# A buffer of shifted input copies dropped; 1x1 products in two 64-row tiles

### What is the reference?

```python
x = x + spectral_conv(_gn(x), w1, w2)        # rfft2, 2 x 32x32 modes mixed over channels, irfft2
n = _gn(x)                                   # normalised for each image and channel
q = conv2d(conv2d(n, q_w, 0), q_dw, 1, groups=c)         # 1x1, then 3x3 depthwise
kv = conv2d(conv2d(n, kv_w, 0), kv_dw, 3, groups=2 * c)  # 1x1, then 7x7 depthwise
k, v = (kv[:, :c], kv[:, c:])
out = ifft2(fft2(patch8x8(q)) * fft2(patch8x8(k))).real  # on 8x8 patches
out = layernorm_over_channels(unpatch(out)) * ln_w + ln_b
x = x + conv2d(out * v, proj_w, 0) + proj_b
```

### What does the change do?

`xs` is dropped. `xh` and `xl` become padded buffers of their own, with 128 partitions: 4 row quarters x 32 channels, 40 rows each (32 of their own and 8 that belong to the neighbours, the edges). The edges are copied from the neighbouring partitions by VectorE for image 0 and by GpSimd for image 1, and the DMAs into `xs` go. A matmul now takes 64 of the partitions, two row quarters, against weights `w_hi` or `w_lo` that are laid out block-diagonally, so that its 96 columns are 48 channels for each of the two quarters. Each pair of windows takes three such matmuls that accumulate (xh w_hi, xh w_lo, xl w_hi), and the two halves of the partitions (`side`) work in turn into two banks: 408 matmuls of 96 columns for each pass in place of 272 of 48 columns. There are still 28 fills of 480 float32 columns (the last ones shorter). The load of `T`'s v channels is cut in four and issued later, and the loads of image 1's x move ahead. Tap fills 11, 13 and 15 are copied by VectorE, not ScalarE. The diff is cut of new semaphore names, buffer declarations of the weights, loops whose count becomes `ROUNDS`, and wait counts.

```diff
@@ -62,7 +62,7 @@
 PAD = TAP // 2
 WR = 16
 TILES = PB + 1
-XR = PS * (RB - 1) + WR
+XR = HQ + WR - PS
 C16 = C // 2
@@ -73,9 +73,11 @@
 GC = 3 * C // G
 assert GC == 4 * CI[0] == 4 * CI[1] + C
 NCH = G * GC
-WIN = RB * TILES
-PER = BANK // GC
-FILLS = -(-WIN // PER)
+WIN = RB // HL * TILES
+PER = BANK // (2 * GC)
+ROUNDS = -(-WIN // PER)
+FILLS = 2 * ROUNDS
+WBD = 2 * NCH
 TURN_BANK = (6, 4)
@@ -98,10 +100,6 @@
-XS_LOADS = [4 if hl < HL // 2 else 3 for hl in range(HL)]
-XS_LAST = [min(HL - 1, (PS * ((min(PER * r + PER, WIN) - 1) // TILES) + WR - 1 - PAD) // HQ) for r in range(FILLS)]
-XS_GROUP = [[hl for hl in range(HL) if (XS_LAST[r - 1] if r else -1) < hl <= XS_LAST[r]] for r in range(FILLS)]
-
 RING = 3
 W16 = 64.0
@@ -118,6 +116,7 @@
 BY_BATCH = ("x", "x_by_row")
 XH_SPLIT, XL_SPLIT = 6, 12
 OUT_PARTS = 4
+V_LOADS = (1, 2, 3, 4)
 SCALED_ON_ACT = 6
 WARM = {"mix": 8, "turn": 8}
 X_HALVES = 4
@@ -132,8 +131,8 @@
 T_FILLS = 2 * PP // FILL_N
 BASIS_FILLS = 4
 FIRST_T, EARLY_T, XH_T, ROWS_T = 2, BASIS_FILLS, BASIS_FILLS + 2, 2 * BASIS_FILLS
-T_DVE = [1]
-FILL_W = [int(n) for n in np.cumsum([0, 2 * C, 1, NCH])]
+T_DVE = [1, 11, 13, 15]
+FILL_W = [int(n) for n in np.cumsum([0, 2 * C, 1, WBD])]
 T_ACT = [f for f in range(T_FILLS) if f not in T_DVE]
...
@@ -275,10 +275,9 @@
         turning = ExitStack()
         XCs = sb(turning, "XCs", [P, M1 // 4, 4, C])
         turning.close()
-        fill_sb = sb(early, "fill_sb", [2 * TAPS, FILL_W[-1] + 7])
-        tq, tapscale_sb, wf_rows = (fill_sb[:, a:z] for a, z in zip(FILL_W, FILL_W[1:]))
-        wf = wf_rows[0:3 * C]
-        sb(early, "gap0", [P, M1 // 4 * 4 * C - 168])
+        fill_sb = sb(early, "fill_sb", [P, FILL_W[-1] + 7])
+        tq, tapscale_sb, wf = (fill_sb[0:rows, a:z] for rows, a, z in zip((2 * TAPS, 2 * TAPS, P), FILL_W, FILL_W[1:]))
+        sb(early, "gap0", [P, M1 // 4 * 4 * C - FILL_W[-1] - 7])
         fh_sb = sb(early, "fh_sb", [P, 2 * NKY])
         gw_sb = sb(early, "gw_sb", [P, 4 * KX])
         ones_sb = sb(early, "ones_sb", [P, 1])
@@ -315,18 +314,14 @@
         T = sb(ctx, "T", [P, NCH, 2, PP])
         xk = sb(ctx, "xk", [P, GC, RB, TILES])
-        xs = sb(ctx, "xs", [3 * C, TILES, XR, PS], F16)
+        xh = sb(ctx, "xh", [P, TILES, XR, PS], F16)
+        xl = sb(ctx, "xl", [P, TILES, XR, PS], F16)
+        sb(ctx, "gap5", [P, TILES * PS // 2 * (PS * (RB - 1) + WR - 2 * XR)])
         x1 = [sb(ctx, f"x1_{i}", [P, PIX]) for i in range(B)]
-        halves = ExitStack()
-        xl = sb(halves, "xl", [P, TILES, HQ, PS], F16)
-        sb(halves, "gap3", [P, 8 * BANK - TILES * HQ * PS // 2])
-        xh = sb(halves, "xh", [P, TILES, HQ, PS], F16)
-        halves.close()
-
         qks = sb(ctx, "qks", [P, 4 * RING, BANK])
-        sb(ctx, "xh_tail", [P, 8 * BANK + TILES * HQ * PS // 2 - 4 * RING * BANK])
+        sb(ctx, "gap6", [P, 8 * BANK + TILES * HQ * PS // 2 - 4 * RING * BANK])
         QQ, KS = ([[qks[:, 4 * i + 2 * k + e] for i in range(RING)] for e in range(2)] for k in range(2))
...
@@ -432,12 +426,20 @@
             src = x1[i][:, :].rearrange("p (r w) -> p r w", w=W)
             n, h = PS - PAD, XH_SPLIT
+            t = t[:, :, PAD:PAD + HQ, :]
             return ([(t[:, 0, :, PAD:PS], src[:, :, 0:n])] +
                     [(t[:, a:z, :, :].rearrange("p t r c -> p r t c"),
                       src[:, :, PS * a - PAD:PS * z - PAD].rearrange("p r (t c) -> p r t c", c=PS))
                      for a, z in ((1, h), (h, XL_SPLIT), (XL_SPLIT, PB))] +
                     [(t[:, PB, :, 0:PAD], src[:, :, W - PAD:W])])
+        def edges(t):
+
+
+            above = [(slice(2 * C, 4 * C), slice(0, 2 * C)), (slice(C, 2 * C), slice(2 * C, 3 * C))]
+            return ([(t[to, :, 0:PAD, :], t[frm, :, HQ:HQ + PAD, :]) for to, frm in above] +
+                    [(t[to, :, PAD + HQ:XR, :], t[frm, :, PAD:PAD + XR - PAD - HQ, :]) for frm, to in above])
+
         def x1_part(i, j):
             return x1[i][:, 2 * BANK * j:2 * BANK * (j + 1)].rearrange("p (r s w) -> p s r w", s=2, w=W)
@@ -494,34 +496,6 @@
             sp.wait_ge(s1_filled, 4)
             sp.dma_start(Y[:, :, :], spectra.rearrange("j q m e -> (j q m) e")).then_inc(y_in, 16)
-
-        def sp_xs(sp, b, d):
-
-
-            if d:
-                sp.wait_ge(pw_filled, b * (G * FILLS) + G * FILLS * d)
-            def load(s, src, a, z, hl):
-                sp.dma_start(xs[s * C:(s + 1) * C, a:z, PAD + hl * HQ:PAD + (hl + 1) * HQ, :],
-                             src[GROUP[hl] * C:(GROUP[hl] + 1) * C, a:z, :, :]).then_inc(xs_in[hl], 16)
-
-            first, n, twice = HL // 2, b * 2 + 2 * d, (2,) if d else ()
-            sp.wait_ge(xh_made, n + 1)
-            for hl in range(first):
-                load(0, xh, 0, XH_SPLIT, hl)
-            sp.wait_ge(xh_made, n + 2)
-            for hl in range(first):
-                load(0, xh, XH_SPLIT, TILES, hl)
-                for s in twice:
-                    load(s, xh, 0, TILES, hl)
-            for hl in range(first, HL):
-                for s in (0, *twice):
-                    load(s, xh, 0, TILES, hl)
-            sp.wait_ge(xl_made, b + d + 1)
-            if b + d > 0:
-                sp.wait_ge(xl_made_pool, b + d)
-            sp.wait_ge(pads_zero, n + 2)
-            for hl in range(HL):
-                load(1, xl, 0, TILES, hl)
         def sp_body(sp, b, last):
@@ -538,8 +512,11 @@
                 for e in range(2):
                     own, other = 64 * e, 64 - 64 * e
                     sp.dma_start(QQ[e][i][other:other + 64], QQ[e][i][own:own + 64]).then_inc(swapped[i], 16)
-            if not last:
-                sp_xs(sp, b, 1)
+                if not last and u in V_LOADS:
+                    ch = C // len(V_LOADS)
+                    k = ch * V_LOADS.index(u)
+                    sp.dma_start(T[:, 2 * C + k:2 * C + k + ch, :, :], toep_v[:, 2 * PP * k:2 * PP * (k + ch)].rearrange(
+                        "p (c t n) -> p c t n", c=ch, t=2)).then_inc(toep_in, 16)
             settle(sp)
             size = PIX // OUT_PARTS
             for q in range(OUT_PARTS - last):
@@ -611,16 +588,9 @@
             sp.wait_ge(basis_in[1], 16)
             load_basis(sp, 3)
             sp.wait_ge(joined, 2 * CHUNKS)
-            for h, landed in enumerate((y_in, basis_in[2])):
+            for h, landed in enumerate((y_in, basis_in[2], basis_in[3], x1_in[1][0])):
                 sp.wait_ge(landed, 16)
                 sp_x(sp, 1, h)
-
-
-            sp.wait_ge(xs_zero, 2)
-            sp_xs(sp, 0, 0)
-            for h in range(X_HALVES // 2, X_HALVES):
-                sp_x(sp, 1, h)
-            sp.dma_start(T[:, 2 * C:3 * C, :, :], toep_v.rearrange("p (c t n) -> p c t n", c=C, t=2)).then_inc(toep_in, 16)
             sp_body(sp, 0, False)
             sp_body(sp, B - 1, True)
@@ -629,16 +599,26 @@
             pool.wait_ge(gn_chain, n * GN_LINKS - 1)
             nc.gpsimd.tensor_tensor(gst[:, 7:8], gst[:, 9:10], mhalf[:, 0:1], ALU.pow).then_inc(gn_std, 1)
-        def pool_pads(pool, n):
-
-            settle(pool)
-            pool.wait_ge(gn_sums, n)
-            for t, last_unit in ((xh, UNITS - 3), (xl, UNITS - 1)):
-                if n > 1:
-                    pool.wait_ge(inv_filled, (n - 2) * UNITS + last_unit + 1)
-                nc.gpsimd.memset(t[:, 0, :, 0:PAD], 0.0)
-                nc.gpsimd.memset(t[:, PB, :, PAD:PS], 0.0).then_inc(pads_zero, 1)
-
+        def pool_zero(pool):
+
+            for t in (xh, xl):
+                for part in (t[:, 0, :, 0:PAD], t[:, PB, :, PAD:PS]):
+                    nc.gpsimd.memset(part, 0.0).then_inc(edges_zero, 1)
+            pool.wait_ge(edges_zero, 4)
+            for t in (xh, xl):
+                for part in (t[0:C, :, 0:PAD, :], t[3 * C:4 * C, :, PAD + HQ:XR, :]):
+                    nc.gpsimd.memset(part, 0.0).then_inc(edges_zero, 1)
+            pool.wait_ge(edges_zero, 8)
+
+        def pool_edges(pool):
+
+
+            pool.wait_ge(xh_made, 4)
+            pool.wait_ge(xl_made, 2)
+            pool.wait_ge(xl_made_pool, 1)
+            for n, (to, frm) in enumerate(edges(xh) + edges(xl)):
+                nc.gpsimd.tensor_copy(to, frm).then_inc(edges_pool, 1)
+                pool.wait_ge(edges_pool, n + 1)
         def pool_xl(pool, i):
...
@@ -693,19 +673,17 @@
             pool.wait_ge(tq_chain, 3)
             pool.wait_ge(w16_chain, 3)
-            nc.gpsimd.memset(xs[:, :, 0:PAD, :], 0.0).then_inc(xs_zero, 1)
-            nc.gpsimd.memset(xs[:, :, PAD + H:XR, :], 0.0).then_inc(xs_zero, 1)
+            pool_zero(pool)
             pool.wait_ge(consts_in, 16 * NCONST)
             for scaled in (lnw_sb, lnb_sb):
                 nc.gpsimd.tensor_scalar(scaled[:, :], scaled[:, :], 1.0 / W16, None, ALU.mult).then_inc(ln_scaled, 1)
-            pool_pads(pool, 1)
             pool_gn(pool, 1)
             pool_residual(pool, 1)
             pool_gn(pool, 2)
-            pool_pads(pool, 2)
             pool_layernorm(pool, 0)
```

(163 more changed lines are left out.)

### What did one profiled run look like?

One profiled execution on the slowest core, in us unless ns is written; L12 is line 12 of the kernel. 1 busy time (PEld: TensorE's weight loads), 2 busy tenths in 40 slices (PEclk: granted clock), 3 DMA queues, 4 the chain that ended last, 5 costly groups with the idle time before them and its releaser, 6 DMA issues.

```text
span 324.0 us, 9283 instructions; the slowest of 8 cores (317.5 to 324.0 us)
## 1 busy us (share of the span) xinstructions
PE 286.1 (88%) x4044; PEld 213.2 (66%) x4044; DVE 176.0 (54%) x334; ACT 179.7 (55%) x344; POOL 29.5 (9%) x44
## 2 busy tenths in 40 slices
PE   0988986999888877699999999998899998999983
PEld 1938664887687876666556766666776658656662
DVE  0678130345407694516158935997831358477945
ACT  1455354421356985537777678165656779541741
POOL 5000000111210104000000000230031000000200
PEclk9976886888888686668888999999999999999999
DMA  6999999962447599513244034915905541220006
GB/s 162 329 329 359 344 339 323 349 182 85 146 112 226 181 162 243 243 38 90 72 99 99 4 85 95 207 20 109 294 7 136 120 98 37 63 69 2 0 8 254
DMA packets 25383, 49.56 MB, mean 153 GB/s; under 512 B 3158, under 2 KB 15160, under 8 KB 23168
## 3 DMA queue, kind: packets, MB, share of 16 engines
q1 hardware_dynamic: 24584, 48.60, 52.2%
q10 hardware_dynamic: 504, 0.25, 0.3%
q0 software_dynamic: 256, 0.13, 0.2%
HBM read 30.29 MB, written 4.72 MB: 108 GB/s over the span
## 4 chain that ended last, share of the span: by engine, by line
PE 65%; DVE 14%; ACT 7%; issue 6%; DMA 5%; SPq 1%; POOL 0%; ACTq 0%; DVEq 0%; POOLq 0%
PE bank L850 24%; PE bank L840 7%; PE bank L1073 6%; PE bank L911 4%; ACT xk L1261 3%; PE bank L1096 3%; DMA rotate_sb<-in_rotate 3%; PE bank L735 3%; PE bank L1112 3%; PE bank L993 3%; PE bank L977 3%; PE bank L798 2%; DMA xs<-xl 2%; PE bank L748 2%; DVE o_sb L1670 2%
## 5 line engine op out<-in xcount | busy, mean ns | idle before, releaser
L850 PE MATMUL bank<-xk,T 128*64 128x256 f32 x768 | 103.1, 423 | 2.4 <-ACT xk L1261 2.4
L850 PEld LDWEIGHTS bank<-xk,T 128*64 128x64 f32 x768 | 63.2, 143 | 40.8 <-issue 9.6
L1307 ACT ACTIVATE qks<-bank 64x512 f32<-64x512 f32 x64 | 37.9, 592 | 31.8 <-PE bank L850 31.4
L1601 DVE TENSOR_TENSOR qks<-qks 128x512 f32<-128x512 f32 x32 | 20.5, 688 | 41.6 <-DMA qks<-qks 41.6
L840 PE MATMUL bank<-w,xs 96*128 96x48 f16 x1088 | 34.9, 188 | 6.8 <-issue 4.1
L840 PEld LDWEIGHTS bank<-w,xs 96*128 96x128 f16 x1088 | 32.6, 99 | 10.9 <-issue 7.6
L1261 ACT ACTIVATE xk<-bank 128x480 f32<-128x480 f32 x60 | 32.2, 575 | 10.4 <-PE bank L840 9.7
L1593 DVE COPY xk<-bank 128x480 f32<-128x480 f32 (+1 forms) x52 | 30.3, 623 | 13.5 <-PE bank L840 12.7
L735 PE MATMUL bank<-fh_sb,xt 128*128 128x128 f32 x128 | 19.4, 328 | 7.3 <-DMA xt<-in_x_by_row 7.3
L735 PEld LDWEIGHTS bank<-fh_sb,xt 128*128 128x128 f32 x128 | 19.2, 244 | 7.3 <-issue 7.3
L1073 PE MATMUL bank<-Wm,bd 128*32 128x128 f32 x512 | 19.4, 310 | 2.8 <-issue 2.8
(11 more groups left out here) (130 smaller groups left out, 375.5 us busy)
## 6 DMA issues: line engine op xcount, KB each, us to landing
Wm<-in_mix_w SPq DMA_DIRECT2D x16, 1024.0 KB, 24.9
xt<-in_x_by_row SPq DMA_DIRECT2D x8, 512.0 KB, 10.9
x<-in_x SPq DMA_DIRECT2D x8, 512.0 KB, 5.3
qks<-qks SPq DMA_DIRECT2D x64, 64.0 KB, 2.0
qks<-qks SPq DMA_DIRECT2D x32, 128.0 KB, 2.3
out_y<-x SPq DMA_DIRECT2D x7, 512.0 KB, 5.5
xs<-xh SPq DMA_DIRECT2D x8, 272.0 KB, 6.0
xs<-xl SPq DMA_DIRECT2D x8, 272.0 KB, 6.4
```

What stands on the lines that cost most here:

```text
L850: last = nc.tensor.matmul(bank[to][64 * e:64 * e + 64, i * NP:(i + 1) * NP], T[:, g * GC + ch, t, :], xk[:, ch, :, t:t + PB].rearrange("p ...
L1307: last = nc.scalar.activation(dst[e][u % RING][64 * e:64 * e + 64], bank[4 + ty][64 * e:64 * e + 64, :], ACT.Copy)
L1601: last = nc.vector.tensor_tensor(KS[e][u % RING], QQ[e][u % RING], KS[e][u % RING], ALU.mult)
```

### What were the times without the change?

| what | value |
|---|---|
| time before, median of 3 runs | 326.51 us (325.04 to 328.5) |
| profiled execution | 326.17 us, span of its slowest core 324.0 us |
| spans of the 8 cores | 317.5 to 324.0 us |
| PE busy | 286.1 us (88%) in 4044 matmuls |
| PE weight loads busy | 213.2 us (66%) |
| VectorE busy | 176.0 us (54%) |
| ScalarE busy | 179.7 us (55%) |
| chain that ended last | PE 65%, DVE 14%, ACT 7%, issue 6%, DMA 5% |

### What did the forecast say?

TensorE with the engines that empty its banks was taken to bound the four passes, the first also waiting for buffer copies. -3.5 + 2.5 + 2 + 2.5 = +3.5 us gave 330 us, 8 in 10 between 323 and 339.

### Faster or slower?

Change in run time: +2.1%.

The change made the kernel slower: 333.16 us (median of 4 runs, 332.02 to 335.68) against 327.34 us for the kernel before, ratio 1.021 with a 95% interval of 1.015 to 1.026. The profiled execution's slowest core has a span of 330.1 us (324.0 before); the median of its eight cores went from 319.6 to 328.65, by 9 us, and the slowest core of the kernel before stood 1.9 us behind the next.

What follows compares the result with a forecast made beforehand.

Steps and rivals of the forecast that it cites:

- Gain ahead of the filters: Before and in the first pass: dropped DMA, in-place edges and VectorE tap fills give 2.5 us net, filters behind 1 more.
- Price of a pair of matmuls: In the 1x1 convolution's passes: 96 columns take 50 ns, a side-by-side pair 50 to 54, 204 pairs 10.2 to 11 us.
- Who sets the pace: In the passes: ScalarE's 15 copies (8.6 us) set the pace before; now TensorE would, at 10.2 to 11 us.
- own way to the other side: In the passes: a pair hides the 10 ns too, takes 40 ns; a pass stays 8.2 us behind ScalarE, total 323 us.
- Edge copies on GpSimd: Third pass: its edge copies on GpSimd just fit, and the pass costs 2 us more.
- rival of weight loads that add up in full: In the passes: weight loads of the two row tiles add up, a pair takes 80 ns, and 340 us is passed.

### Why was the prediction right in its direction and short in size?

**The main cause.** The change made the kernel 2.1% slower (327.34 to 333.16 us) because three of the four passes of the 1x1 convolution got longer, by 4.2, 3.8 and 3.5 us. The largest cause shown is how soon a PSUM bank comes free. With the two row tiles, two banks fill together and end together, and with four banks only two such rounds are in flight: stream, 0.2 us until the last matmul has ended, a copy of 0.67 us, 0.14 us to the next matmul. Two rounds take about 1.67 us, though TensorE could stream them in 1.26. The same kernel with six banks in rotation went from a ratio of 1.021 (1.015 to 1.026) to 0.989 (0.978 to 1.000), and its cores at like granted clock from 328.95 to 323.0 us; the old kernel with its own matmuls, but two fills made in turn, got 3.9% slower (2.3 to 5.6%). How much of the loss is the loop: six banks take 4.5 of the 11.2 us back that the last three passes lost in the median core, and 2.1 in the first; the paired fills alone put 8.0 us on the same three passes of the old kernel. With six banks these passes are still 2.0 to 2.3 us longer each than before the change. In that kernel the chain of the fourth pass is TensorE's own stream (177 and 126 matmuls without a wait for a bank) and 1.2 us of stops put down to issue, and ScalarE's copies take 616 ns where they took 575; which of these makes up the rest was not separated.

On this the Trainium skill, page "TensorEngine Tiling (Array Packing)", section "Gotcha 1: PSUM Pressure", says that row tiles write to different PSUM banks and that row tiling raises the pressure on PSUM. The traces here agree: with the row tiles two banks fill at once, and behind 0.63 us of stream stand 1.04 us of end, copy and hand-over.

**Gain ahead of the filters: right in size, other shares.** The prediction took 3.5 us off for dropping the DMA into `xs`, for the moved copies of tap fills, and for the clock of the first filters. From the start of `xh` to the first filter it is 26.5 us where it was 28.45, and the filters up to the second pass take 34.2 where they took 36.2: 3.9 us in all. These are the slowest core of each kernel. There the pass does begin 2.5 us sooner; in the median of eight cores it is 1.0, as TensorE stopped for up to 3.1 us in its row products ahead of the pass in some cores. Three copies by VectorE are worth about 0.4 us by the trace of a kernel without them. A part was not named at all: the 2 MB load of T used to run beside the first pass, and with it there again TensorE stood still for 4.3 us in the pass (2.1 to 4.3 in the eight cores).

**Price of a pair of matmuls: the step that failed.** The prediction read 30 ns for a matmul of 48 columns as 20 ns of columns and 10 beside them, and so gave one of 96 columns 50 ns and a pair 50 to 54. It is 42 ns, for a pair and also for a tile alone; that the two tiles run side by side was right. The 30 ns were never the price of a matmul. In the fourth pass of the kernel before, at granted clock 1.00:

```profile
265.54 1.17 PE L840 MATMUL bank<-w,xs 96*128 96x48 f16 x40
267.61 7.07 PE L840 MATMUL bank<-w,xs 96*128 96x48 f16 x232 [0.90 <-ACT xk L1261]
266.97 8.16 ACT L1261 ACTIVATE xk<-bank 128x480 f32<-128x480 f32 x15
```

The first 40, whose banks are free, start 25 ns apart (1.17 us less the 0.18 that one matmul shows, over 39). The 232 behind them also start 25 ns apart within a fill, but across most ends of a fill 0.07 to 0.23 us pass from one start to the next, until a bank is free. Busy time hides these pauses, as each matmul counts as busy for 0.18 us. The pace comes from ScalarE, which copies its 15 fills of the pass in 8.16 us without a gap: the 30 ns were the pace of the copies spread over the matmuls. A sign of it stood in the rows: 140 of the short matmuls took 4.21 us at granted clock 0.89 and again 4.21 us at 1.00. And the 8.6 us of the prediction for 15 copies (15 times the mean of 575 ns) counts the overlap of one copy with the next twice; end to end they took 8.16.

On the 42 ns the Trainium skill, page "TensorE: Matmul & The Clock Gate", section "Wait — 56ns, not 53.3ns?", states that at 2.4 GHz matmuls start N / 2.4 GHz and about 2.5 ns apart; an estimate by that is 42.5 ns for 96 columns. The trace of the changed kernel agrees: pairs start at 267.90, 267.94, 267.98, 268.02 us, at granted clock 1.00 (the level of 2.4 GHz). In its first pass, at 0.81, they start 50 ns apart.

**Who sets the pace: the step that hid the first error.** The prediction let the busier of two engines, TensorE with 10.2 to 11 us or ScalarE with 8.6, set the length of a pass. With the true 42 ns a pass streams in 204 x 42 = 8.6 us, level with the 8.6 us of copies that the prediction counted. The prediction's own way to the other side (a pair in 40 ns, a pass unchanged, 323 us) would then have come about, if the busier engine set the length of a pass. It does not: the last three passes cost 11.5 us more, and not the 7 forecast. The prediction compared two engines' busy times and left out the loop through the banks between them. With one price too high and one wait left out, the sum came to +3.5 us where the spans show +6.1; 1.8 us of the trace's account lie ahead of the changed part, so the changed parts cost 7.5 net. That the measured 333 us lie in the stated range is therefore luck in part: two errors of opposite sign, and a kernel before whose slowest core stood behind the others (the median core got 9 us slower, the slowest 6.1).

**Edge copies on GpSimd: right.** They ran from 219.76 to 225.26 us, before the third pass began at 226.43.

**The rival of weight loads that add up in full (a pair in 80 ns, 340 us and more): wrong.** A tile's weight loads hide: with all matmuls of one row tile made before those of the other, still 42 ns for each matmul.

### To carry to other kernels

Before two row tiles (or any pair of fills) are made side by side, write down the loop of a bank: stream of a fill, end of its last matmul, copy, hand-over. Divide by the number of rounds in flight, and compare that with the stream of the filling engine and the copies of each emptying one; no pass can be shorter than the longest of them. Take the price of one instruction from a stretch in which nothing holds it up, not from a mean over a stretch that another engine paces. If fills end in pairs, banks have to be added or the ends staggered. When the idle time of both the filling and the emptying engines grows together, look for such a loop. And see where a large load lands in time: beside the many short matmuls of the first pass it came with a stop of TensorE of 2.1 to 4.3 us, with nothing in the program waiting.

### What did the runs show of the hardware that was not expected?

- Matmuls of 96 columns with 64 rows follow each other at 42 ns in one row tile at granted clock 1.00, and the other tile's run at the same time for nothing: 15 pairs in 0.63 us.
- Matmuls of 48 columns with 96 rows, each with its own weight load, start 25 ns apart at granted clock 0.81 and above, and 40 ns apart at 0.50 (first pass of the kernel before).
- A 2 MB load beside the first pass came with a stop of TensorE put down to issue in each of eight cores, 2.1 to 4.3 us (0.8 us at most in that pass of the changed kernel). In the traced core, where it was 4.3 us, the granted clock went from 0.81 to 0.50, the level of 1.2 GHz (stretches of 3 us: 0.56 from 124 us, 0.50 from 127 us). That TensorE waited for its own instructions is argued, not shown. For it speaks the timing: in every core a packet of the instruction queue lands within the stop, and the matmuls go on 1.3 to 1.5 us behind its landing. The amount says nothing, as the same queue moved the same 4 packets from 115 to 135 us in the changed kernel, which has no such stop.
- ScalarE's copy of 128x480 from PSUM took 615 ns in the mean in the changed kernel and 573 in the old kernel with paired fills. The changed kernel writes runs of 5 elements and the old ones runs of 10, and the order in which it reads the bank differs too; which of them is the cause, if either, was not tried.
